# A fused layer on eight cores: start-up order, bank of the first turned maxima, and GpSimd's memsets and pair sums moved

### Which function is being tuned?

```python
def reference(...):
    mod = (silu(c) @ wmod).reshape(2, 6, 1, 512)
    sa, ca, ga, sb, cb, gb = (mod[:, i] for i in range(6))
    # gates: sign kept, magnitude at least 0.25
    h = layernorm(x) * (1 + ca) + sa            # x: 2 x 1024 x 512
    x = x + ga * attention(h, Wqkv, Wproj, bproj)   # 16 heads, softmax over 1024 keys
    h = layernorm(x) * (1 + cb) + sb
    gate = silu(h @ ((wq_gate - 128) * s_gate).T)   # hidden 1408
    up = h @ ((wq_up - 128) * s_up).T
    return x + gb * ((gate * up) @ ((wq_down - 128) * s_down).T)
```

### What does the change do?

At the start the filler before the first sum is cut from 14 to 9 products and no longer waits for x, single fillers of 2 stand between the modulation sums, and the turns of x come one sum later. The turn of the first group's maxima uses two banks of S instead of M. VectorE splits the key and query weights (parts 0 and 1), GpSimd only the value weights (part 2), and that once the first block's hT_lo is made. The two later memsets of the ones row stand right after the first rstd on GpSimd instead of ahead of the pair sums. Statistics of the second block and the normalisations move by a use. Only the last pair of units stays direct; low parts of the projection weights come earlier, and the last rounds of maxima are spread over more units.

```diff
-STATS_AT = (None, ("Q", 0, 0), ("V", 1, 0))
-NORM_AT = (("K", 0, 1), ("K", 1, 0), ("V", 1, 1))
+STATS_AT = (None, ("V", 0, 0), ("V", 1, 0))
+NORM_AT = (("Q", 0, 0), ("K", 1, 0), ("V", 1, 1))
...
-WP_LO_AT = (3, 3, 4, 5)
-
-STEP_ROUNDS = (2, 2, 2, 2, 2, 2, 0, 0) + (2, 2, 0, 0, 0, 0, 0, 0)
+WP_LO_AT = (1, 2, 3, 4)
+
+STEP_ROUNDS = (2, 2, 1, 1, 1, 1, 0, 0) + (1, 1, 1, 1, 1, 1, 0, 0) + (1, 1, 0, 0, 0, 0, 0, 0)
...
     def direct(j):
 
-        return 2 * j % NKT == NKT - 2
+        return j == PAIRS - 1
...
+    def turned_m(g):
+
+        return S[:, 0:2, :] if g == 0 else M
...
-            if n == TURNED:
-
-                pe.wait_ge(mrow_ready, 1)
-
             wait(pe, max_done, n - 1)
...
-            pe.wait_ge(max_done, rounds)
-            wait(pe, mrow_ready, g)
+            if g == 0:
+                pe.wait_ge(hT_full_ready, NCH * KT)
+                pe.wait_ge(hT_hi_ready, NCH * KT)
+            else:
+                pe.wait_ge(max_done, rounds)
+                wait(pe, mrow_ready, g)
             for r in range(HG * OT):
                 h, qt = r // OT, r % OT
-                mm = pe.transpose(M[0:1, r // 4, r % 4 * P:(r % 4 + 1) * P], nmax[:, g % 2, h, qt:qt + 1], ident[:, :])
+                mm = pe.transpose(turned_m(g)[0:1, r // 4, r % 4 * P:(r % 4 + 1) * P], nmax[:, g % 2, h, qt:qt + 1], ident[:, :])
...
-        pe.wait_ge(x_loaded[0], 16)
-        keep_clock(14, M[:, 0, 0:P])
+        keep_clock(9, M[:, 0, 0:P])
         for ch in range(NCH):
             uses = uses_of(ch)
             for i, use in enumerate(uses):
                 project(USE_AT[use])
-                if use == ("S", 0, CA):
+                if use in (("P", 0, CA), ("S", 0, CA)):
+                    keep_clock(2, M[:, 0, 0:P])
+                if use == ("P", 0, SA):
                     turn_x(0, range(2))
-                if use == ("P", 0, SA):
+                if use == ("S", 0, SA):
                     turn_x(0, range(2, KT))
-                if use == ("S", 0, SA):
-                    keep_clock(4, M[:, 0, 0:P])
+                    keep_clock(2, M[:, 0, 0:P])
...
-                    turn_m(0, TURNED)
+                    turn_m(0, 0)
...
-        low_w()
+        low_w(0)
         split_x(0)
-        stats_x(1, range(CT // 2))
+        low_w(1)
...
-                if use == ("K", 0, 0):
-                    stats_x(1, range(CT // 2, CT))
+                if use[:2] == ("K", 0):
+                    stats_x(1, range(use[2] * CT // 2, (use[2] + 1) * CT // 2))
...
             root(slice(0, CT), rstd_ready)
             if ch == 0:
 
-                for part in (1, 2):
-                    pool.wait_ge(w_hi_ready[part], 1)
-                    nc.gpsimd.tensor_tensor(w_lo[:, part, :, :], w_raw[:, part, :, :], w_hi[:, part, :, :].bitcast(FP32),
-                                            ALU.subtract).then_inc(w_lo_ready[part], 1)
+                pool.wait_ge(rstd_ready, 1)
+                for g in range(NHG, NG):
+                    ones_row(g)
+                pool.wait_ge(w_hi_ready[2], 1)
+                pool.wait_ge(hT_lo_ready, KT)
+                nc.gpsimd.tensor_tensor(w_lo[:, 2, :, :], w_raw[:, 2, :, :], w_hi[:, 2, :, :].bitcast(FP32),
+                                        ALU.subtract).then_inc(w_lo_ready[2], 1)
...
-        for g in range(NHG, NG):
-            ones_row(g)
-
         wait_keys(pool, NCH - 1)
```

More of the change, by code:

```diff
@@ L806, in copy_m @@
             nc.scalar.activation(q_stack[g // NHG][STACK:STACK + 1, g % NHG, :, :].rearrange("p h t -> p (h t)"),
-                                 M[0:1, :, :].rearrange("p h t -> p (h t)"), ACT.Copy).then_inc(mrow_ready, 1)
+                                 turned_m(g)[0:1, :, :].rearrange("p h t -> p (h t)"), ACT.Copy).then_inc(mrow_ready, 1)
         def high_ctx(g):
@@ L939, in take_max, with low_w @@
                 nc.vector.tensor_reduce(nmax[:, g % 2, :, :], half_max[:, g, :, :, :], AX.X, ALU.max, negate=True).then_inc(nmax_ready, 1)
-        def low_w():
-            dve.wait_ge(w_hi_ready[0], 1)
-            nc.vector.tensor_tensor(w_lo[:, 0, :, :], w_raw[:, 0, :, :], w_hi[:, 0, :, :].bitcast(FP32), ALU.subtract).then_inc(w_lo_ready[0], 1)
+        def low_w(part):
+            dve.wait_ge(w_hi_ready[part], 1)
+            nc.vector.tensor_tensor(w_lo[:, part, :, :], w_raw[:, part, :, :], w_hi[:, part, :, :].bitcast(FP32),
+                                    ALU.subtract).then_inc(w_lo_ready[part], 1)
         def split_x(ch):
```

### Where does the old version spend its time?

The page is one execution under the profiler, slowest core; times in us unless marked ns, Lnnn a source line. Parts: engine busy times, 40 slices in busy tenths (PEclk is TensorE's granted clock), DMA queues, the critical chain, the costliest instruction groups (busy, mean ns, idle before and its releaser), DMA issues.

```text
span 213.8 us, 4554 instructions; the slowest of 8 cores (209.9 to 213.8 us)
## 1 busy us (share of the span) xinstructions
PE 195.8 (92%) x1476; PEld 150.0 (70%) x1476; DVE 132.4 (62%) x256; ACT 90.4 (42%) x134; POOL 104.8 (49%) x93
## 2 busy tenths in 40 slices
PE   5989879999999999899999998999999969999960
PEld 6966469987769995778555554556655859999940
DVE  5542987959874776697872799499714762111141
ACT  2014623524825623323786575666474053222220
POOL 7720457604921491469987495485481222222230
PEclk9999999999999999999999999999999988999998
DMA  5999986986871994057599892980000000000002
GB/s 114 307 305 325 333 288 154 231 258 146 212 279 64 214 234 185 3 105 189 184 329 324 269 82 65 340 238 2 3 0 0 5 2 3 0 0 0 3 5 101
DMA packets 8521, 31.54 MB, mean 148 GB/s; under 512 B 1968, under 2 KB 2992, under 8 KB 6704
## 3 DMA queue, kind: packets, MB, share of 16 engines
q1 hardware_dynamic: 6512, 28.06, 45.1%
q0 software_dynamic: 1056, 2.62, 5.6%
q10 hardware_dynamic: 928, 0.54, 1.1%
HBM read 22.82 MB, written 0.52 MB: 109 GB/s over the span
## 4 chain that ended last, share of the span: by engine, by line
PE 75%; DVE 10%; issue 5%; DMA 3%; SPq 3%; ACT 1%; POOL 0%; DVEq 0%; ACTq 0%; POOLq 0%
PE S L696 9%; PE S L557 9%; PE A L570 8%; PE M L533 8%; PE M L605 5%; PE M L706 5%; PE A L586 4%; PE A L453 3%; PE A L418 3%; DMA k_stack<-stage 3%; PE A L444 3%; PE A L446 3%; PE A L445 3%; SPq L278 3%; PE S L438 3%
## 5 line engine op out<-in xcount | busy, mean ns | idle before, releaser
L934 DVE TENSOR_REDUCE half_max<-M 128x1 f32<-128x512 f32 x64 | 42.9, 688 | 18.3 <-PE M L533 17.2
L852 ACT ACTIVATE probs<-S 128x1024 f32<-128x1024 f32 x32 | 32.6, 1026 | 15.6 <-PE S L557 9.9
L1184 POOL TENSOR_TENSOR psum<-probs 128x1024 f32<-128x1024 f32 x12 | 28.6, 2381 | 17.2 <-ACT probs L852 16.7
L533 PE MATMUL M<-k_stack,q_stack 96*128 96x512 f32 x64 | 27.3, 429 | 1.3 <-DVE half_max L934 1.3
L557 PEld LDWEIGHTS S<-q_stack,k_stack 97*128 97x128 f32 x128 | 17.8, 188 | 9.2 <-issue 8.6
L557 PE MATMUL S<-q_stack,k_stack 97*128 97x256 f32 x128 | 22.5, 298 | 0.2
L696 PEld LDWEIGHTS S<-xs,ffn_w_r 128*128 128x128 f32 x160 | 20.9, 196 | 0.7
L696 PE MATMUL S<-xs,ffn_w_r 128*128 128x256 f32 x160 | 21.1, 287 | 0.0
L1003 DVE TENSOR_SCALAR_CACHE_REDUCE ffn_w_r<-ffn_int 128x704 fp32r<-128x704 uint32 x24 | 20.0, 879 | 0.0
L570 PE MATMUL A<-probs,v 128*32 128x256 f32 x256 | 19.6, 389 | 0.0
L533 PEld LDWEIGHTS M<-k_stack,q_stack 96*128 96x128 f32 x64 | 12.0, 188 | 9.8 <-issue 9.4
(11 more groups left out here) (125 smaller groups left out, 384.4 us busy)
## 6 DMA issues: line engine op xcount, KB each, us to landing
wmod_sb<-wmod SPq DMA_DIRECT2D x6, 1024.0 KB, 10.6
xin<-x SPq DMA_DIRECT2D x4, 1024.0 KB, 9.9
k_stack<-stage SPq DMA_DIRECT2D x32, 128.0 KB, 3.8
ffn_int<-wg SPq DMA_DIRECT2D x1, 2816.0 KB, 11.6
ffn_int<-wu SPq DMA_DIRECT2D x1, 2816.0 KB, 20.0
ffn_int<-wd SPq DMA_DIRECT2D x1, 2816.0 KB, 11.2
k_stack<-stage POOLq DMA_DIRECT2D x16, 128.0 KB, 3.7
wp_raw<-wproj SPq DMA_DIRECT2D x1, 1024.0 KB, 5.8
```

The costliest lines, as they stand in the source:

```text
L533: pe.matmul(M[:, n % 2, :], q_stack[b][0:STACK, hg, h, qt * P:(qt + 1) * P], k_stack[b][0:STACK, hg, h, half * BANK:(half + 1) * BANK], st ...
L852: nc.scalar.activation(probs[:, u % PSLOTS, :, :].rearrange("p h t -> p (h t)"), S[:, u % 2 * 2:u % 2 * 2 + 2, :].rearrange("p h t -> p (h ...
L934: nc.vector.tensor_reduce(half_max[:, g, h, qt, half:half + 1], M[:, n % 2, :], AX.X, ALU.max).then_inc(max_done, 1)
L1184: nc.gpsimd.tensor_tensor(psum2[:, j % 2, :, :], probs[:, 2 * j % PSLOTS, :, :], probs[:, (2 * j + 1) % PSLOTS, :, :], ALU.add).then_inc(p ...
```

### How long did it take before?

| | before |
|---|---|
| time, median of 3 runs | 216.34 us (215.63 to 216.41) |
| profiled execution, its own time | 215.33 us |
| its span on the slowest core (core 1) | 213.8 us; the cores 209.9 to 213.8 us |
| TensorE products / weight loads busy | 195.8 us (92%) / 150.0 us (70%) |
| VectorE / ScalarE / GpSimd busy | 132.4 us (62%) / 90.4 us (42%) / 104.8 us (49%) |
| mean granted TensorE clock of core 1 | 0.988 |
| chain that ended last | TensorE 75%, VectorE 10%, issue 5%, DMA 3% |

### What happened to the run time?

The kernel now needs 2.2% more time.

The changed kernel takes 221.33 us (median of 4 runs, 220.94 to 221.77) where the kernel before takes 216.38 us (4 runs): a ratio of 1.022, 95% interval 1.018 to 1.026. By the medians it is slower by 4.95 us. The ratio is of the runs in the faster of the chip's two states alone; two of the four runs after (221.65 and 221.77 us) were in the slower one.

What follows compares the result with a forecast made beforehand. The prediction took TensorE, busy 92% of the span, to bound nearly every stage, with the start deciding. It summed 2.0 - 0.9 - 1.3 - 0.8 = -1.0 us, and a little more, to 215.0 us, range 210.8 to 217.3.

Steps and rivals of the forecast that it cites:

- the memsets shut VectorE out of the normalisation: At the start, both GpSimd memsets get in among the first four normalisations, so x is ready at about 21.7 us instead of 14.7.
- The size of that term, +2.0 us at the end of the first split: First token block: the split of x ends at about 29.7 us instead of 27.7, a loss of 2.0 us.
- the strongest way to be wrong: At the start, TensorE idles some 5 us, its granted clock falls and the first products run slow: about 218 us.
- The gain if the memsets did no harm: At the start, memsets slip behind all four normalisations; the first split ends 3.5 us earlier than before, time about 211 us.
- the 3.0 us that the prediction saw behind the start: Gains after the start: 0.9 us from the first maxima's turn, 1.3 from pair sums, 0.8 from shorter early waits.
- The turn of the first maxima through the banks of S instead of M, -0.9 us: Behind the start, the turn of the first maxima no longer waits for M, saving 0.9 us.
- Three pair sums on GpSimd, -1.3 us: Three more pairs are summed on GpSimd, each sparing TensorE half of 0.86 us: 1.3 us saved.
- shorter early waits, -0.8 us: Early waits for maxima shrink and the memsets no longer precede the first pair sum: an estimated 0.8 us saved.
- the case that the sum was built on: Whole kernel, with both memsets among the four normalisations: 2.0 us lost at the start against later gains, giving 215.0 us.

### Why was the prediction wrong?

The prediction was 215.0 us, a small gain; measured were 221.33 us against 216.38 before, a ratio of 1.022 (1.018 to 1.026). The main cause is the new place of two GpSimd memsets, released by the same semaphore as VectorE's first normalisation. With the memsets alone put back the changed kernel took 213.91 us, 0.9905 of before (0.986 to 0.995); with the memsets alone moved the kernel before took 223.80 us, 1.037 (1.032 to 1.043). Their place costs some 6.8 us; the rest of the change gains about 2, of which 1.2 is there at the first round of maxima.

1. **That the memsets shut VectorE out of the normalisation: right, nearly to the number.** The prediction read it from two rows of before, a small copy that lasted 3.13 us beside a memset and a subtraction held by GpSimd's split of a weight, and put the normalised x at 21.7 us. It came at 21.65: four instructions in 8.44 us instead of 1.91, the first two lasting 3.80 and 3.81 us, each ending 0.3 us after a memset of 3.5 or 3.6. The Trainium skill, page "SBUF — State Buffer", section "SBUF: two separate sides", says that GpSimd and a VectorE instruction in a mode that uses two ports contend for one port pair that is locked for a whole instruction, and that the other blocks fully; the trace agrees, by the 3.80 us. The runs also show who comes next: the two engines took turns.

2. **The size of that term, +2.0 us at the end of the first split (the first block of x made into high and low parts): the step that failed.** Q of the first block began 4.5 us later than before (34.4 against 29.9 us, means of the cores). The prediction moved VectorE's chain and left TensorE's pace as it was, although it had found some 5 us of idling there. TensorE idled 5.04 us, its granted clock fell from 1.00 to 0.50, the 1.2 GHz level, and the turns of x took 1.94 us instead of 1.06, the sum between them 1.71 instead of 0.95 (the second figures from a run with filler products in the wait). So the first split ended at 30.7 us, not 29.7. With filler in the wait the clock stayed at 1.00, the normalisation stayed at 8.44 us, and Q began at 32.5 us: the clock is 2.0 us of the loss. The other 2.6 us are more than the 2.0 forecast, since the end of the split was not the whole measure: 3.8 us of key products were left after it instead of 2.5, and 3.4 still with the clock kept (the split there ended at 29.3 us, Q began at 32.7 on that core). VectorE's last subtraction is no longer held, so TensorE stands further back in its products when the split ends. The prediction had it as the strongest way to be wrong, at 218 us; it belonged in the sum, since it followed from the idling that the prediction itself forecast.

3. **What followed from the late start was not counted.** The first round of maxima came 6.6 us later than before: TensorE waited 1.1 us for the normalisation of the second block, and on the slowest core 2.0 us (0 to 2.4 by core) for the transfer of the restacked queries. With the memsets back that last wait is gone but for 0.2 us on one core, and the first maxima come 1.2 us earlier than before; with filler in the wait it was left on one core alone (0.9 us), and the first maxima came 2.9 us earlier than with the change.

4. **The gain if the memsets did no harm, 3.5 us at the first split (211 us in all): the split gained more, the kernel less.** (Added to the 3.0 us that the prediction saw behind the start, 3.5 us give 209.8, not 211.) With the memsets back the split of x ended at 23.5 us, 4.2 earlier than before (the slowest core of each), but Q began only 2.3 us earlier, since TensorE then had its key products still to do, and the first maxima only 1.2 us earlier: TensorE waited 1.1 us for the second block's normalisation, which now stands after Q.

5. **The turn of the first maxima through the banks of S instead of M, -0.9 us: the wait went, the time hardly did.** The wait of 0.9 us is gone, and the stretch from the first maxima to the first scores is 0.7 us shorter than before. But with the memsets back, where that wait is gone too, the stretch is as long as before, 55.9 against 56.0 us: there TensorE's other waits for maxima ahead of the scores grew from 0.8 to 1.7 us (1.1 to 1.7 by core). So the 0.9 us is not shown to be worth anything by itself.

6. **Three pair sums on GpSimd, -1.3 us, and shorter early waits, -0.8 us: TensorE's work shrank, the time did not.** The waits for maxima ahead of the scores did not shrink (point 5), and within the attention stage they stayed at 0.5 us. In the attention stage TensorE is busy 53.0 us instead of 54.4, as forecast, and yet with the memsets back the stage takes 55.5 us instead of 55.2. The rounds of maxima now fall on units in which VectorE also converts weights, so that it comes later to the scaling of a row (sd_bc), into a pair sum of GpSimd beside which it did not stand before: 2.2 us instead of 0.69. It is then late with the inversions and what ScalarE waits for behind them, and TensorE idles 2.1 us more in three waits. With the memsets back, the rounds put back in their old units gave a stage of 55.2 us, since there the scaling fell beside the added sum of pair 7 (units 14 and 15); pair 7 summed by TensorE again gave 55.5, since the spread rounds still led into the next sum; both together gave 54.3, and the three waits were gone. The prediction had costed TensorE's share, and not what the sums and the moved rounds would do to VectorE: the same holding as in point 1, in another place. The Trainium skill's page "SBUF — State Buffer", same section, names this case too (a VectorE instruction with two inputs in SBUF against a GpSimd one that reads SBUF); the 2.2 us instead of 0.69 agree with it.

With the 4.5 us at Q in the sum instead of 2.0, and without the gains that did not come, the case that the sum was built on would have come out as a loss.

### What carries over to other kernels?

Two GpSimd memsets of 3.5 us, released by the same semaphore as a row of short VectorE instructions, cost VectorE nearly their whole length here, 6.5 us of 7. Long GpSimd work is better put where VectorE waits or reads PSUM: the maxima's reductions out of PSUM took 0.69 us each, beside a pair sum or not. When a forecast finds that TensorE will idle as long as here, 5.04 us, price what runs after it at the lower clock, or give it filler (the 1.67 us of idling that the filler left did not cost the clock). And a sum moved to GpSimd is only free if no VectorE instruction that it holds up, as it did the row scalings, falls beside it: look for that in the trace, as well as at the busy time. Moving VectorE's other work can bring such an instruction beside a sum that was there all along.

### What did the runs show of the hardware that was not expected?

- A VectorE instruction released 0.01 us before the memset by the records (13.21 and 13.22 us) was still held until the memset had ended: 3.80 us. The start in the record thus does not show which of the two goes first.
- The turns alternate: after the first memset (ended 16.73 us) the second started at 16.85 and held the second normalisation to 20.74 us, with the first normalisation in between (3.61 us for this memset instead of 3.51).
- With the rounds of maxima in their old units, two row scalings were held by two pair sums one after the other (2.49 and 2.86 us instead of 0.69 each).
